# Logits turned by VectorE's 32x32 transposes, features projected in 32-row tiles, residual rows added on TensorE

## The diff under test

Four things change, with the tables of steps moved to suit.

- Logits: VectorE transposes the logits in 32x32 squares from one PSUM bank straight into another. The copy to SBUF and TensorE's transposes go. Since only squares of 32 are turned, a partition then holds one token of a quarter and the heads of one quarter of the partitions (`QB`); the softmax tiles, the mask, the skewed store (4 stores of 128 partitions a block, in two halves by tokens) and the band's layout follow.
- Features: displacements fill 128 partitions, two heads in each tile of 32 rows, and the weights are laid out for each of the four tiles. Each projection is made of matmuls of 32 rows; the start's copies and their order change with it. The diagonal weights are built on GpSimd and not loaded.
- Residual rows: two matmuls by the identity add them to the sum in PSUM; VectorE's additions and the load of `xt` go.
- The four passes over w1 and w2 for the mean of their magnitudes stand in steps 0 to 3, where two of them stood ahead of the first unit, and the ternary rounding goes in 8 pieces over steps 14 to 25. The softmax's subtraction of the last block goes to VectorE in both halves.

```diff
-OUT_AT = 1
-TURN_AT = 2
-TANH_AT = 3
-COMBINE_AT = 5
+TURN_AT = 1
+TANH_AT = 2
+COMBINE_AT = 3
...
-LAST = 23
-FILL_AT = {2: 4, 3: 3, 8: 8}
+LAST = 21
+FILL_AT = {1: 6, 2: 8, 6: 8}
...
-ABS_AT = (0, 1)
-TOTAL_AT = 3
-TERN_AT = (14, 18, 22, 26)
+ABS_AT = (0, 1, 2, 3)
+TOTAL_AT = 5
+TERN_AT = (15, 16, 18, 19, 21, 22, 24, 25)
...
-            def skew(b, part):
-
-                sp.wait_ge(exp_done, 2 * b + part + 1)
+            def skew(b, half):
+
+                sp.wait_ge(exp_done, 2 * b + half + 1)
+                for q in (2 * half, 2 * half + 1):
+                    dst = bass.AP(tensor=scratch.tensor,
+                                  offset=((b % 2) * P + q * QUAD) * ROW + (q % 2 * QUAD + 1) * HPG,
+                                  ap=[[BAND * HPG, HG], [ROW + HPG, QUAD], [1, RUN]])
+                    sp.dma_start(dst, E_[:, b % 2, q, :]).then_inc(skew_out[b % 2][half], 16)
...
+            displacements()
             act.wait_ge(small_in, 16)
             act.wait_ge(half_bias_made, 1)
             nc.scalar.mul(half_bias[:], dbias, 0.5).then_inc(half_bias_made, 1)
-            for k in range(CHUNKS):
-                if chunk_on_act(k):
-                    chunk_out(k)
-                if k < 2:
-                    weight_size(0, k)
+            chunk_out(3)
+            chunk_out(2)
+            now_out()
...
-            def logits_out(r):
+            def logits_turned(r):
                 dve.wait_ge(slot_used, GRP * (r + 1))
-
-                wait(dve, lt_full, r - 1)
-                nc.vector.tensor_copy(lg_sb[:, r % 2, :], lg_ps[r % 2][:]).then_inc(lg_evac, 1)
+                wait(dve, logit_done, r)
+                to = lt_ps[:].rearrange("p (q n h) -> p h q n", q=QB, h=HPG)
+                nc.vector.transpose(to, lg_ps[r % 2][:].rearrange("p (h q n) -> p h q n", h=HPG, q=QB)).then_inc(lt_full, 1)
...
-                nc.vector.tensor_tensor(row, row, xt[:, b, :], ALU.add).then_inc(sum_done, 1)
-                dve.wait_ge(sum_done, k + 1)
                 nc.vector.bn_stats(stats[:, k, :], row).then_inc(stat_done, 1)
...
-            for k in range(CHUNKS):
-                if not chunk_on_act(k):
-                    chunk_out(k)
-            dve.wait_ge(pos_made, 1)
+            chunk_out(0)
+            now_out()
+            chunk_out(1)
+            strain(0)
+            strain(1)
+            dve.wait_ge(chunk_dve, 3)
             nc.vector.memset(lg_ps[0][:], 0.0)
-            dve.wait_ge(chunk_dve, CHUNKS // 2)
             nc.vector.memset(lg_ps[1][:], 0.0).then_inc(zeros_done, 1)
-            for g in range(LEAD):
+            for g in range(2, LEAD):
                 strain(g)
...
-            def now_features(to, b, k, heads):
-
-                return nc.tensor.matmul(to, group_w[:, k, :, :].rearrange("p o f -> p (o f)"),
-                                        shift[:, 0:heads, UW - 1 + b * P:UW - 1 + (b + 1) * P], start=True, stop=True)
+            def now_features(to, b, q, heads):
+
+                for i in range(2):
+                    n = min(2, heads - 2 * i)
+                    if n > 0:
+                        ins = nc.tensor.matmul(to[:, 2 * i:2 * i + n, :], group_w[quarter(q), i, :],
+                                               shift[quarter(q), 0:n, UW - 1 + b * P:UW - 1 + (b + 1) * P],
+                                               start=(i == 0), stop=(2 * i + n == heads))
+                return ins
...
-                for k in range(HG // 2):
-                    now_features(now_ps[:, HPG * k:HPG * (k + 1), :], b, k, HPG)
-                now_features(now_ps[:, NH // 2:DVE_HEADS, :], b, HG // 2, DVE_HEADS - NH // 2).then_inc(now_full, 1)
+                for q in range(3):
+                    heads = HPG if q < 2 or b == 0 else DVE_HEADS - 2 * HPG
+                    ins = now_features(now_ps[:, HPG * q:HPG * q + heads, :], b, q, heads)
+                ins.then_inc(now_full, 1)
...
+            def project_past():
+
+                for o in range(UW):
+                    for i in range(2):
+                        for q in range(HG):
+                            ins = nc.tensor.matmul(chunk_bank[q][FEAT * o:FEAT * (o + 1), 2 * P * i:2 * P * (i + 1)],
+                                                   group_w[quarter(q), i, 0:FEAT], shift[quarter(q), :, o:P + o],
+                                                   start=(i == 0), stop=(i == 1))
...
-            def turn_logits(r):
-                pe.wait_ge(lg_evac, r + 1)
-
-                if r == 0:
-                    pe.wait_ge(tern_step, 4)
-                wait(pe, logit_done, r)
-                for h in range(HPG):
-                    to = lt_ps[:].rearrange("p (y a w j g) -> p a j g y w", y=2, a=PARTS, w=RW, j=2)
-                    ins = nc.tensor.transpose(to[:, h // 2, h % 2, :, :, :],
-                                              lg_sb[:, r % 2, h * P:(h + 1) * P], ident[:])
-                ins.then_inc(lt_full, 1)
...
             def project_attention(b):
+                pe.wait_ge(o_norm, b + 1)
+                for c in range(CC):
+                    nc.tensor.matmul(sum_ps[:, c * P:(c + 1) * P], xp[:, c, W + b * P:W + (b + 1) * P], ident[:],
+                                     start=(c == 0), stop=False)
                 pe.wait_ge(ot_evac, b + 1)
...
                 if n == 0:
                     nc.tensor.matmul(y, ones_bf[:], bias_parts[:, P:P + C], start=True, stop=False)
+                    for c in range(CC):
+                        nc.tensor.matmul(sum_ps[:, c * P:(c + 1) * P], x1T[:, c, :], ident[:], start=False, stop=False)
```

More of the change, by code:

```diff
@@ L32 @@
 PARTS = 2
-SLOTH = NH // PARTS
+QUAD = 32
+QB = P // QUAD
+RUN = W * HPG
 ROW = NH * BAND
 FC = FF // P
-QUAD = 32
 MASKED = -1e30
@@ new lines @@
+ATTN_AT = (17, 17, 17, 13)
+TURN_ATTN_AT = (18, 18, 18, 14)
+ATTN_OUT_AT = (19, 19, 19, 14)
+PROJECT_AT = (19, 19, 19, 15)
+STATS_AT = (20, 20, 20, 16)
+NORM_AT = (21, 21, 21, 16)
+TOKENS_AT = (21, 21, 21, 17)
+TOKENS_OUT_AT = (22, 22, 22, 17)
+HIDDEN_AT = ((22, 22, 22, 17), (23, 23, 23, 17), (24, 24, 24, 18), (24, 24, 24, 18))
+GELU_AT = ((24, 24, 24, 19), (25, 25, 25, 19))
+FEED_AT = ((25, 25, 25, 19), (26, 26, 26, 20))
+FEED_STATS_AT = (27, 27, 27, 21)
+RESULT_AT = (27, 27, 27, 21)
+LAST = 21
@@ L222, in round_due, with head_halves, by_head, maxima @@
             return r - 1 if rest == 0 and 1 <= r <= ALL // GRP else None
[L225 to L247, removed]
+        chunk_bank = (lg_ps[0], lg_ps[1], sum_ps, turn_ps)
+        def head_halves(b):
+            return (slice(0, 2), slice(2, 4)) if b == TB - 1 else (slice(0, QB),)
+        def by_head(b, q):
+            return E_[:, b % 2, q, :].rearrange("p q (w h) -> p q h w", h=HPG)
+        def maxima(b, q):
+            n = q.stop - q.start
+            return mx[:, b % 2, q, :].unsqueeze(3).to_broadcast([P, n, HPG, W]).rearrange("p q h w -> p q w h")
+        def by_offset(b, q):
+            return E_[:, b % 2, q, :].rearrange("p q (w h) -> p q w h", h=HPG)
         def logits_of(y):
-            return lt_ps[:, RW * NH * y:RW * NH * (y + 1)].rearrange("p (a n) -> p a n", a=PARTS)
+            return lt_ps[:].rearrange("p (q y n) -> p q y n", q=QB, y=2)[:, :, y, :]
         def feature_tokens(b):
@@ L275, in ternary_bank, with past_ready, now0_ready @@
             return (sum_ps, turn_ps)[n % 2]
[L277 to L285, removed]
+        def past_ready(eng):
+            eng.wait_ge(chunk_act, 3)
+            eng.wait_ge(chunk_dve, 3)
+        def now0_ready(eng):
+            eng.wait_ge(chunk_act, 3)
+            eng.wait_ge(chunk_dve, 2)
         def features_ready(eng, b):
             if b == 0:
-                chunks_ready(eng)
+                past_ready(eng)
             else:
@@ L396, in exponentials @@
             def exponentials(b):
[L397 to L400, removed]
+                for q in head_halves(b):
+                    act.wait_ge(sub_done, 2 * b + q.stop // 2)
+                    e = E_[:, b % 2, q, :].rearrange("p q n -> p (q n)")
+                    nc.scalar.activation(e, e, ACT.Exp).then_inc(exp_done, (q.stop - q.start) // 2)
             def hidden_gelu(b, n):
@@ L443, in now_at @@
             if b == 0:
-                return now0[:, first - NH // 2:last - NH // 2, :]
+                return now0[:, first - DVE_HEADS:last - DVE_HEADS, :]
             return now[:, first - DVE_HEADS:last - DVE_HEADS, (b - 1) * P:b * P]
@@ L472, in _ @@
                                       ident[QUAD * n:QUAD * (n + 1), QUAD * n:QUAD * n + FC]).then_inc(pool_made, 1)
-                pool.wait_ge(pool_made, 6 + n)
+                pool.wait_ge(pool_made, 5 + n)
             nc.gpsimd.memset(ones_bf[:], 1.0).then_inc(pool_made, 1)
+            pool.wait_ge(pool_made, 8)
+            pool.wait_ge(group_in, 16)
+            pool.wait_ge(diag_made, 1)
+            for q in range(HG):
+                rows = slice(QUAD * q, QUAD * (q + 1))
```

(60 more changed lines are left out.)

243 lines of the change are left out of this document (120 added, 123 removed).

## What the kernel has to compute

```python
disp = (x @ W_disp.T)                       # per head and token: 16 numbers
strain = disp_win - disp[:, :, :, None, :]  # 64 earlier tokens less the token itself
fused = strain @ strain_fused_w.T + strain_fused_b          # 32 numbers a pair
bond_feats, damage_feats = (fused[..., :BD], fused[..., BD:])
pos_feat = rel_pos_emb[:delta] @ pos_proj_w.T
bond_logits = (gelu(bond_feats + pos_feat) @ bond_out_w.T)[..., 0]
damage = sigmoid((gelu(damage_feats) @ damage_out_w.T)[..., 0] + damage_out_b)
logits = where(cmask, bond_logits - damage * 10.0, -inf)
weights = softmax(logits, axis=-1)          # over the 64 offsets
out = einsum('bhtw,bhtwd->bhtd', weights, val_win)
x = layernorm(x + out.reshape(Bx, Tx, Cx) @ c_proj_w.T)
h = gelu(x @ ternary(W1).T + b1)            # 1024 wide; ternary: -1, 0 or 1 by the mean |W|
x = layernorm(x + h @ ternary(W2).T + b2)
```

## Baseline

| | before |
|---|---|
| time, median of 3 runs | 242.51 us (241.33 to 243.5) |
| span of the profiled execution, slowest core | 240.4 us |
| spans of the 8 cores in it | 229.0 to 240.4 us |
| TensorE busy (weight loads apart) | 194.9 us, 81% |
| VectorE busy | 154.5 us, 64% |
| ScalarE busy | 148.5 us, 62% |
| GpSimd busy | 146.5 us, 61% |
| chain of waits, shares of the span | PE 33%, issue 21%, DVE 20%, POOL 14%, ACT 6%, DMA 3% |

### Its profile

One profiled execution on the slowest core, in us unless ns is written; L12 is line 12 of the kernel. 1 busy time (PEld: TensorE's weight loads), 2 busy tenths in 40 slices (PEclk: granted clock), 3 DMA queues, 4 the chain that ended last, 5 costly groups with the idle time before them and its releaser, 6 DMA issues.

```text
span 240.4 us, 3718 instructions; the slowest of 8 cores (229.0 to 240.4 us)
## 1 busy us (share of the span) xinstructions
PE 194.9 (81%) x1352; PEld 105.6 (44%) x1352; DVE 154.5 (64%) x216; ACT 148.5 (62%) x115; POOL 146.5 (61%) x100
## 2 busy tenths in 40 slices
PE   6898989799876616999759997975999957995492
PEld 5443444324331212254226544421565646983391
DVE  3216999466999993799995459999505573124302
ACT  2052999943997299589959979796998033100010
POOL 3639798949598696599889939987940002000000
PEclk9955699758999965699979999997799995897599
DMA  5999229225990035000003700000360003700000
GB/s 104 271 265 324 97 74 196 31 72 127 196 188 11 0 86 174 1 3 1 3 0 87 178 0 22 3 1 1 78 181 29 3 0 82 184 0 22 3 0 22
DMA packets 14435, 18.74 MB, mean 78 GB/s; under 512 B 1072, under 2 KB 11536, under 8 KB 14416
## 3 DMA queue, kind: packets, MB, share of 16 engines
q1 hardware_dynamic: 14416, 18.49, 32.3%
HBM read 12.98 MB, written 5.51 MB: 77 GB/s over the span
## 4 chain that ended last, share of the span: by engine, by line
PE 33%; issue 21%; DVE 20%; POOL 14%; ACT 6%; DMA 3%; SPq 1%; DVEq 1%; POOLq 0%; ACTq 0%
POOL ring L500 12%; PE lg_ps L783 11%; DVE ring L562 9%; ACT ring L385 4%; DMA w<-w1T 3%; PE now_ps L742 3%; PE sum_ps L895 3%; PE turn_ps L824 3%; PE sum_ps L884 2%; PE sum_ps L841 2%; PE lg_ps L902 2%; DVE mx L610 2%; PE turn_ps L884 1%; DVE lg_sb L554 1%; ACT hT L412 1%
## 5 line engine op out<-in xcount | busy, mean ns | idle before, releaser
L500 POOL TENSOR_TENSOR ring<-past,now 128x896 f32<-128x896 f32 (+7 forms) x64 | 125.9, 2009 | 11.5 <-PE lg_ps L783 7.5
L385 ACT ACTIVATE ring<-ring,posb 128x2048 f32<-128x2048 f32 (+7 forms) x64 | 117.0, 1894 | 1.1 <-DVE ring L562 1.1
L562 DVE TENSOR_TENSOR ring<-past,now_ps 128x1152 f32<-128x1152 f32 (+7 forms) x64 | 80.1, 1277 | 16.8 <-PE now_ps L742 13.1
L783 PE MATMUL lg_ps<-ring,small 128*32 128x512 f32 (+14 forms) x512 | 69.9, 634 | 2.9 <-ACT ring L385 2.7
L515 POOL TENSOR_TENSOR rstd<-ve,minus_half 128x1 f32<-128x1 f32 x8 | 4.4, 551 | 62.6 <-DVE ve L653 62.6
L783 PEld LDWEIGHTS lg_ps<-ring,small 128*32 128x32 f32 x512 | 11.6, 114 | 25.0 <-issue 13.9
L394 ACT ACTIVATE th<-lt_ps,half_bias 128x256 f32<-128x256 f32 x16 | 7.5, 466 | 23.2 <-PE lt_ps L797 23.2
L742 PE MATMUL now_ps<-shift,group_w 64*128 64x512 f32 (+1 forms) x24 | 13.5, 717 | 6.4 <-DVE ring L562 6.4
L406 ACT ACTIVATE hT<-sum_ps 128x512 f32<-128x512 f32 x4 | 2.3, 587 | 24.2 <-PE sum_ps L884 24.2
L554 DVE COPY lg_sb<-lg_ps 128x512 f32<-128x512 f32 x16 | 11.0, 686 | 8.7 <-PE lg_ps L783 8.6
L797 PE MATMUL lt_ps<-ident,lg_sb 128*128 128x128 f32 x64 | 10.9, 294 | 6.1 <-DVE E_ L601 6.1
(11 more groups left out here) (113 smaller groups left out, 236.7 us busy)
## 6 DMA issues: line engine op xcount, KB each, us to landing
band<-band_scratch SPq DMA_DIRECT2D x8, 512.0 KB, 5.8
band_scratch<-E_ SPq DMA_DIRECT2D x4, 512.0 KB, 11.2
past<-features SPq DMA_DIRECT2D x4, 512.0 KB, 10.3
band_scratch<-E_ SPq DMA_DIRECT2D x16, 128.0 KB, 2.4
w<-w1T SPq DMA_DIRECT2D x1, 1024.0 KB, 8.2
w<-w2T SPq DMA_DIRECT2D x1, 1024.0 KB, 12.8
past<-features SPq DMA_DIRECT2D x4, 256.0 KB, 5.5
now<-features SPq DMA_DIRECT2D x4, 224.0 KB, 10.8
```

Source lines behind the costliest of these rows:

```text
L385: nc.scalar.activation(v, v, ACT.Gelu, bias=posb[:, u:u + 1]).then_inc(gelu_done, 1)
L500: nc.gpsimd.tensor_tensor(to, before, at, ALU.subtract).then_inc(diff_pool, 1)
L562: nc.vector.tensor_tensor(to, before, at, ALU.subtract).then_inc(diff_dve, 1)
L783: ins = nc.tensor.matmul(lg_ps[r % 2][32 * hg:32 * hg + 32, :].rearrange("p (h t) -> p h t", h=HPG)[:, :, lo:P], wlog[:, s, :], ring[:, g ...
```

## Timing with the edit

The edit saved 5.0% of the run time.

The kernel after takes 228.2 us (median of 4 runs, 227.31 to 230.18), the kernel before 243.0 us in the same comparison (median of 4 runs, 241.33 to 244.43). The ratio is 0.9503, with a 95% interval of 0.942 to 0.9586: 5% faster. The profiled execution after spans 225.6 us on its slowest core.

What follows compares the result with a forecast made beforehand. Bound by the streams of units, GpSimd's setting the pace, to about 170 us, then a 70 us drain of TensorE and VectorE waiting for each other; 3.0 + 1.8 + 2.7 = 7.5 us, from 242.5 to 235.0 us, range 228 to 242.

Steps and rivals of the forecast that it cites:

- The start, 3.0 us, through GpSimd's stream: Start: moving both w1 passes away begins VectorE some 5 us earlier, pace-setting GpSimd about 3 us earlier; gain 3.0 us.
- Projecting a block's own features, 1.8 us: Next block's features, 3.03 and 4.18 us on the chain: overlapping 32-row tiles remove 3.6 us, half counted, 1.8 us.
- VectorE's transpose of a round's logits at the price of its copy: Turning the last rounds' logits: VectorE's transpose should cost about what its copy did, 686 ns.
- The way to be slower that the forecast named: VectorE's transpose through PSUM takes three times 686 ns, 22 us in all, near 246 us; slower by over 1%: 0.11.
- The drain, 2.7 us: Last 70 us: no TensorE transposes or hand-over, no VectorE additions, less the residual rows' matmuls; gain 2.7 us.
- the skewed store is off the chain: Skewed store: its smaller runs cost nothing on the chain, as TensorE was busy with the feed-forward layer then.

## Afterwards

### Why the prediction was right in its direction and half right in its reasons

The forecast was 235.0 us, from 3.0 us at the start, 1.8 us for projecting a block's own features, and 2.7 us in the drain. The time was 228.2 us: 14.8 us less than before, where 7.5 had been forecast. It lies just inside the stated range of 228 to 242 us, and that it does is luck: the largest gain came through a cause that the forecast did not name, and one of its three terms did not come at all.

The main cause is the new start with its features projected in 32-row tiles. It took TensorE's long stretch out of the start, and with it the lateness of the slowest cores. In the kernel before, the start's feature matmuls lasted from 7.6 to 14.7 us, and the first GELU came between 17.8 and 26.6 us. Two cores were late, and ran all or most of these matmuls at 1.2 GHz: on one the granted clock fell to 0.50 at 11.12 us, in their midst, and on the other the first clock record comes at 30.54 us and the matmuls took the same times as at 0.50. The metric is the slowest core, so the latest start counted. With 32-row tiles the same matmuls lasted 3.31 to 3.4 us on all 8 cores and ended before the clock fell, and never lasted more than 5.0 us in any profiled run of a kernel that has them. With the new start put into the kernel before, the weight passes left in front and the logits, the residual rows and the step tables as before, the ratio was 0.9637 (0.9539 to 0.9734): 231.25 us, most of the gain. With the weight passes moved alone the ratio was 1.0026 (0.9955 to 1.0096): nothing. With both it was 0.9543 (0.9449 to 0.9637), and the whole change has 0.9503. How the parts of the new start share the gain was not run apart: the tiles, the order of the copies, the displacements on 128 partitions (8 matmuls instead of 16) and the loads. The traces speak for the tiles, whose matmuls are what the clock had stretched.

*The start, 3.0 us, through GpSimd's stream.* Wrong in its reason and too small. The step said that GpSimd's stream sets the pace and that the passes over w1 hold it back. But a GELU needs VectorE's heads and GpSimd's heads, and VectorE began at 22.00 us on the profiled core where GpSimd began at 16.09 us. GpSimd made 7 units ahead, as many as the ring has slots, and stopped: its lead brought the first GELU no earlier. With the passes moved alone GpSimd began at 12.2 to 13.0 us on six of the cores, and the time did not move. The first GELU of the profiled core, 23.07 us before against 13.04 us after, is 10.0 us, more than three times the term. Only behind short projections do the passes count: with them put back in front, the kernel after took 232.26 instead of 228.2 us (ratios 0.9626 and 0.9503, with intervals that overlap).

The step also took one core's trace for all. In the profiled execution before, two cores spanned 240.4 and 239.4 us and the other six 229.0 to 232.4 us, so the profiled core was one of two late ones; the rows of a quick core (first GELU at 17.89 us, matmuls of the start at half the time) would have shown what made it late.

*Projecting a block's own features, 1.8 us.* The mechanism held, and the term was rather too small: in the chain of waits it stood twice before, for 3.03 and 4.18 us, and once after, for 2.08 us. With the new start in the kernel before and the weight passes left in front, which projects the later blocks in 32-row tiles too, the third and fourth of the four blocks took 40.9 and 41.3 us on the median core instead of 43.0 and 42.3, together 3.1 us less. Tiles overlap: on the slowest core after, 64 records of the 32x32 matmuls, 378 ns each on average, ran between 7.09 and 9.31 us. The Trainium skill, TensorEngine Tiling (Array Packing), section Key Properties, says that different tiles can load weights and multiply in parallel; the trace agrees, since the 64 records, 24.2 us added up, lie within 2.2 us.

*VectorE's transpose of a round's logits at the price of its copy.* Held: 724 ns against 686. The way to be slower that the forecast named, three times the copy's price, did not come.

*The drain, 2.7 us.* Failed. The forecast counted on TensorE's transposes of the logits and VectorE's additions leaving the drain. From the last GELU to the last normalisation it takes 51.9 us after and 51.5 before, medians of the 8 cores. The transposes and additions did leave it, but the forecast's sentence that the skewed store is off the chain was wrong. It held for the kernel before, whose chain of waits does not touch it; the chain after goes through the store (4.54 us) and the reload (5.37 us) of the last block, and TensorE waits 2.31 us for them on the slowest core. The new store has 4 as its outermost dimension and moved 92 GB/s with two tenths of the DMA engines busy. With the outer dimensions exchanged, so that 32 is outermost, the same pieces, in each other's places, moved at about 210 GB/s, the wait, 0.91 to 2.31 us on seven of the cores, fell to at most 0.99 us, and the kernel took 225.92 us (its ratio, 0.9391, has an interval that overlaps the change's own). The Trainium skill, DMA: Bandwidth & Descriptors, section Rules for kernel authors, says that an outermost dimension below 16 caps how many of the 16 engines a transfer uses; the trace agrees, with two tenths of them busy at 4 and six tenths at 32. The drain's median was 50.7 us with the store so changed, 0.8 us less than before, so the store is not all that the term of 2.7 us missed; the rest stays open.

*What the forecast did not name:* the fourth block is 2.7 us shorter than with the new start and the moved passes alone in the kernel before (41.4 to 38.7 us, median core). It is not TensorE's lighter load: with 56 of the 64 transposes put back on TensorE, the block took 38.5 us. ScalarE's wait of 2.45 us for GpSimd's subtraction, ahead of the exponentials of the third block, is gone, but so are its waits of 4.3 and 2.5 us ahead of the exponentials of the two earlier blocks, and the blocks in which these fell are only some 0.4 and 0.5 us shorter. Whether the direct turn or the earlier steps did it stays open, as does why the first block is 2.3 us longer than with that start alone.

### What to carry to other kernels

When the metric is the slowest core, read the spans of all cores first and compare a late core's start with a quick one's, row by row: a long stretch of TensorE work in the start is paid at the clock that the unluckiest core is granted. Where a clock reads 1.00, compare the times of equal matmuls on two cores before believing it. Where two engines feed a third through a ring, the later one sets the start, and a lead of the other ends with the ring's slots. When a layout changes, look at the outermost dimension of each transfer that changes with it, above all in the drain, where TensorE waited for this one.

### What the hardware showed that was not expected

TensorE's clock in the start is not the same on the 8 cores of one execution. In the profiled execution before, the displacement's 16 matmul records took 3.64 us on core 1 and 1.93 us on core 0. In the feature matmuls that followed, core 0 fell to 0.50 at 11.12 us, while core 2 stayed at full speed until 23.23 us and ran the same matmuls in about half the time. Core 1's feature matmuls were slow from the first to the last; the trace holds no clock record for it before 30.54 us, and its times are those of core 0 at 0.50. In the execution with the passes moved alone the two late cores were again those whose clock fell during these matmuls, at 10.77 and 13.65 us.

The 32-row tiles do not make the clock even, they leave less for it to stretch. In the kernel after with the outer dimensions of its skewed store exchanged, one core's clock records begin only at 13.09 us: the displacement's 8 matmuls took 2.05 us there and 1.06 us on the quickest core, the feature matmuls behind them 5.0 instead of 3.3 us. Its first GELU came at 16.9 us, where the median core's came at 13.05 us; a wait of 1.97 us for the load of the displacement's weights is part of that.
